# A recommendation model on one core: x of chunks 2 to 5 turned at other places, weight splits in smaller pieces

**Profiler page.** The page is one execution under the profiler, slowest core; times in us unless marked ns, Lnnn a source line. Parts: engine busy times, 40 slices in busy tenths (PEclk is TensorE's granted clock), DMA queues, the critical chain, the costliest instruction groups (busy, mean ns, idle before and its releaser), DMA issues.

```text
span 504.6 us, 6670 instructions
## 1 busy us (share of the span) xinstructions
PE 469.7 (93%) x2503; PEld 403.2 (80%) x2503; DVE 362.8 (72%) x431; ACT 245.6 (49%) x361; POOL 252.6 (50%) x213
## 2 busy tenths in 40 slices
PE   2997967968989999999999999999999999999996
PEld 2975845767778888888788888888888888888986
DVE  5358845869777787779686898696775978767651
ACT  1277513845564457444644465544735465444320
POOL 6777877878878886878067834884000000000000
PEclk9999979899989999999999999999999999999997
DMA  8982344054563444544344443534343344324000
GB/s 309 323 268 56 91 115 127 5 141 113 140 170 97 115 126 130 125 125 119 116 123 112 107 141 107 143 96 128 90 133 108 96 122 122 108 79 141 23 0 2
DMA packets 37079, 60.41 MB, mean 120 GB/s; under 512 B 7058, under 2 KB 10770, under 8 KB 37047
## 3 DMA queue, kind: packets, MB, share of 16 engines
q1 hardware_dynamic: 30391, 58.16, 36.2%
q0 software_dynamic: 6656, 1.82, 6.0%
HBM read 55.00 MB, written 4.96 MB: 119 GB/s over the span
## 4 chain that ended last, share of the span: by engine, by line
PE 75%; DMA 7%; DVE 6%; ACT 5%; issue 4%; SPq 2%; DVEq 0%; ACTq 0%
PE psA L413 8%; PE psA L414 8%; PE psB L421 8%; PE psB L416 8%; PE psA L420 8%; PE psB L415 8%; PE psO L440 6%; PE psO L443 6%; PE psO L442 6%; DMA R<-XD 3%; DVE Qb L765 3%; PE psX L391 2%; DMA XD<-X 2%; PE psA L367 2%; ACT QHb L581 2%
## 5 line engine op out<-in xcount | busy, mean ns | idle before, releaser
L345 POOL DMA_INDIRECT E<-in_table,idx x208 | 252.3, 1213 | 94.7 <-issue 62.1
L765 DVE TENSOR_TENSOR Qb<-R,S 117x1024 f32<-117x1024 f32 x93 | 113.3, 1218 | 37.7 <-PE psB L421 20.8
L581 ACT CAST QHb<-Qb 117x1024 fp32r<-117x1024 f32 x95 | 99.9, 1051 | 77.2 <-DVE Qb L765 75.9
L771 DVE TENSOR_TENSOR QLb<-Qb,QHb 117x1024 fp32r<-117x1024 f32 x95 | 115.7, 1225 | 23.5 <-ACT QHb L581 23.2
L413 PE MATMUL psA<-QHb,AH 117*128 117x512 f32 x192 | 77.5, 404 | 11.3 <-ACT QHb L581 10.0
L420 PE MATMUL psA<-QLb,AH 117*128 117x512 f32 x192 | 76.1, 396 | 0.0
L414 PE MATMUL psA<-QHb,AL 117*128 117x512 f32 x192 | 76.0, 396 | 0.0
L416 PE MATMUL psB<-QHb,BL 117*128 117x512 f32 x192 | 75.8, 395 | 0.0
L415 PE MATMUL psB<-QHb,BH 117*128 117x512 f32 x192 | 75.8, 395 | 0.0
L421 PE MATMUL psB<-QLb,BH 117*128 117x512 f32 x192 | 75.6, 394 | 0.0
L587 ACT ACTIVATE A<-psO,shift,scale 128x256 f32<-128x256 f32 x56 | 31.4, 563 | 63.1 <-PE psO L443 63.0
(11 more groups left out here) (141 smaller groups left out, 759.9 us busy)
## 6 DMA issues: line engine op xcount, KB each, us to landing
R<-XD SPq DMA_DIRECT2D x93, 234.0 KB
S<-XD SPq DMA_DIRECT2D x62, 234.0 KB
XD<-X SPq DMA_DIRECT2D x31, 156.0 KB
R<-XD SPq DMA_DIRECT2D x62, 78.0 KB
E<-in_table,idx POOLq DMA_INDIRECT x208
w1raw<-in_w1c SPq DMA_DIRECT2D x3, 832.0 KB, 11.6
d1raw<-in_W SPq DMA_DIRECT2D x1, 2048.0 KB, 21.7
d2raw<-in_W SPq DMA_DIRECT2D x1, 2048.0 KB, 27.6
```

The source lines that it names most:

```text
L345: pool.indirect_dma_start(E[p][:, ND + f, :], None, table, bass.IndirectOffsetOnAxis(ap=idx[:, t, f:f + 1], axis=0), element_offset=f * V ...
L581: copy(grouped(c, g, QHb, QHs)[:, :, :], grouped(c, g, Qb, Qs)[:, :, :]).then_inc(qh_done, 1)
L765: tt(grouped(c, g, Qb, Qs)[:, :, :], R[u][:, :].rearrange("p (a x) -> p a x", a=1).broadcast_to([KR, w, CW]), S[c % 2][:, 0:w, :], ALU.mul ...
L771: tt(grouped(c, g, QLb, QLs)[:, :, :], grouped(c, g, Qb, Qs)[:, :, :], grouped(c, g, QHb, QHs)[:, :, :].bitcast(fp32), ALU.subtract).then_ ...
```

**Old kernel.**

| | before |
|---|---|
| time, median of 3 runs (lowest to highest) | 508.12 us (506.86 to 508.86) |
| the profiled execution's own time | 506.42 us |
| its span | 504.6 us |
| TensorE products busy | 469.7 us, 93% |
| VectorE busy | 362.8 us, 72% |
| ScalarE busy | 245.6 us, 49% |
| GpSimd busy | 252.6 us, 50% |
| gathers (L345) | 208, mean 1213 ns, 62.1 us idle before them by issue |
| products of L415, 117x512 | 192, mean 395 ns |
| mean granted clock | 0.978 |

**Task.**

```python
linear_logits = dense_x @ dense_W + dense_b + lin_emb[fld, discrete_x].sum(axis=1)
x_embeds = emb_W[fld, discrete_x]
h = jnp.concatenate([x_embeds.reshape(x_embeds.shape[0], -1), dense_x], axis=1)
h = relu(bn(h @ W1 + b1)); h = relu(bn(h @ W2 + b2)); h = relu(bn(h @ W3 + b3))   # 1024, 512, 256 wide
dnn_logits = h @ Wout + bout
x0 = jnp.concatenate([x_embeds, dense_x[:, :, None] * dense_proj], axis=1)
xj = x0
for W in (cin_W0, cin_W1, cin_W2):          # 128 filters each
    cin_out = jnp.einsum('bcd,bnd,fcn->bfd', xj, x0, W)
    p_list.append(cin_out.sum(axis=-1))
    xj = cin_out
cin_logits = jnp.concatenate(p_list, axis=1) @ cin_out_W + cin_out_b
return linear_logits + dnn_logits + cin_logits
```

**Patch.** x of chunks 2, 3 and 4 is turned at other steps (the table `late`), and ScalarE copies chunk 2's x ahead of dense tile 0's spreading. Two of W1's four k-tiles are split in the set-up as before, the other two later; W2 is split in four pieces in place of two, W3 in one, at the steps in HIGHS (ScalarE) and LOWS (VectorE). Tile 1's spreading moves from step 2 of chunk 3 to its steps 0 and 5, and its dense transposition from step 5 to 4. The filling products before the pair transposition are 5 of 256 columns in place of 4 of 512. The first products wait for the low half of B only where they use it.

```diff
@@ -54,7 +54,7 @@
 NOUT = len(OUTS)
 NC = NPAIR * NCH
 LEAD = 3
-WARM = 4
+WARM = 5
 JOIN = 3
 HALVES = [slice(0, 4), slice(4, KT)]
 
@@ -62,11 +62,11 @@
 def slots():
 
     jobs = {(n, k): [] for n in range(NC) for k in range(KT)}
-    late = {2: (0, 5), 3: (1, 2), 4: (3, 4), 5: (3, 6), 6: (4, 1)}
+    late = {2: (0, 2), 3: (1, 0), 4: (3, 3), 5: (3, 6), 6: (4, 1)}
     for n in range(2, NC):
         jobs[late.get(n, (n - LEAD, 5))].append(("xt", n))
     for t in range(NT):
-        early = {0: (1, 0), 1: (3, 5)}
+        early = {0: (1, 0), 1: (3, 4)}
         jobs[early.get(t) or ((4 * t - 1, 3) if t % 2 == 0 else (4 * t - 3, 6))].append(("dn", t))
     cost = {1: 11 * K1 // K1, 2: 3 * K1, 3: 3 * K2}
     pause = 20
@@ -87,9 +87,11 @@
 
 
 JOBS = slots()
-SPREAD = {(3, 2) if t == 1 else (4 * t - 3, 3): t for t in range(1, NT)}
-HIGHS = {(2, 3): 0, (2, 6): 1, (3, 1): 2}
-LOWS = {(3, 0): 0, (3, 1): 1, (3, 2): 2}
+SPREAD = {(3, 0) if t == 1 else (4 * t - 3, 3): t for t in range(1, NT)}
+HIGHS = {(0, 4): [(1, 2)], (0, 6): [(1, 3)], (1, 3): [(2, 0)], (1, 6): [(2, 1)],
+         (2, 3): [(2, 2)], (2, 6): [(2, 3)], (3, 0): [(3, 0)]}
+LOWS = {(3, 0): [(1, 2), (1, 3), (2, 0), (2, 1)], (3, 4): [(2, 2), (2, 3), (3, 0)]}
+EARLYK = 2
 PIECES = [(1, 0, K1 // 2), (1, K1 // 2, K1 // 2), (2, 0, K2)]
 
 
@@ -368,12 +370,12 @@
                 if (n + 1) % TB == 0 or n + 1 == N:
                     last.then_inc(t_ps, 1)
             for _ in range(WARM):
-                mm(psX[:, :], w1raw[:, 0, :], w1raw[:, 0:DG, :], start=True, stop=True)
+                mm(psX[:, 0:PW], w1raw[:, 0, :], w1raw[:, 0:2, :], start=True, stop=True)
             pe.wait_ge(id_in, 16)
 
             def turned_pairs():
                 pe.wait_ge(g_done, 1)
-                pe.wait_ge(wl_done[0], 2 * K0)
+                pe.wait_ge(wl_done[0], 2 * EARLYK)
                 for k in range(KT):
                     last = nc.tensor.transpose(psO[k // 4][0:KR, k % 4 * P:(k % 4 + 1) * P], G[:, k, :], ident[:, :])
                     if k in (3, KT - 1):
@@ -408,11 +410,13 @@
                 c, g = n % NCH, k // 2 if k < KT - 1 else "s"
                 return [psA[c % 2], psB[c % 2]] + [grouped(c, g, *q)[:, k % 2, :] for q in ((QHb, QHs), (QLb, QLs))]
 
-            def high_products(n, k):
+            def high_products(n, k, ready=None):
                 a, b, h, l = operands(n, k)
                 mm(a[:, :], AH[:, k, :], h, start=k == 0, stop=False)
                 mm(a[:, :], AL[:, k, :], h, start=False, stop=False)
                 mm(b[:, :], BH[:, k, :], h, start=k == 0, stop=False)
+                if ready is not None:
+                    pe.wait_ge(ready, 2)
                 mm(b[:, :], BL[:, k, :], h, start=False, stop=False)
 
             def low_products(n, k):
@@ -427,7 +431,7 @@
                 o = OUTS.index((n, m))
                 wh, wl, xh, xl = {1: (W1H, W1L, A0H, A0L), 2: (W2H, W2L, A1H, A1L), 3: (W3H, W3L, A2H, A2L)}[n]
                 if m == 0:
-                    pe.wait_ge(wl_done[n - 1], (2 * K0, 2, 1)[n - 1])
+                    pe.wait_ge(wl_done[n - 1], (2 * EARLYK + K0 - EARLYK, K1 // 2, 1)[n - 1])
                     if n == 1:
                         pe.wait_ge(in_l, 4 * i + 4)
                     else:
@@ -451,10 +455,10 @@
             pe.wait_ge(ef_dve, 2)
             direct(S1, psD)
             x_transpose(1)
-            pe.wait_ge(a_lo, 1)
-            pe.wait_ge(bt_lo, 2)
+            pe.wait_ge(a_lo, 2)
+            pe.wait_ge(bt_hi, 2)
             pe.wait_ge(first_hi, 1)
-            high_products(0, 0)
+            high_products(0, 0, bt_lo)
             pe.wait_ge(ef_dve, 3)
             direct(S3, psO[0])
             pe.wait_ge(first_lo, 1)
@@ -534,21 +538,17 @@
             first_weights(1)
             act.wait_ge(t_ps, 3)
             square(copy, 2).then_inc(t2_act, 1)
-            first_weights(2)
-            first_weights(3)
 
             def high_pairs():
                 for j, ks in enumerate(HALVES):
                     act.wait_ge(bt_ps, j + 1)
                     copy(BH[:, ks, :], psO[j][0:KR, 0:(ks.stop - ks.start) * P]).then_inc(bt_hi, 1)
 
-            def high_weights(n):
-                act.wait_ge(d_in[max(n, 1)], 16)
-                if n < 2:
-                    k = slice(n * K2, (n + 1) * K2)
-                    copy(W2H[:, k, :], d2raw[:, k, :]).then_inc(wh_done[1], 1)
-                else:
-                    copy(W3H[:, :, :], d3raw[:, :, :]).then_inc(wh_done[2], 1)
+            def high_weights(n, j):
+                act.wait_ge(d_in[n - 1], 16)
+                k = {1: slice(j, j + 1), 2: slice(2 * j, 2 * j + 2), 3: slice(0, K2)}[n]
+                raw, high = {1: (d1raw, W1H), 2: (d2raw, W2H), 3: (d3raw, W3H)}[n]
+                copy(high[:, k, :], raw[:, k, :]).then_inc(wh_done[n - 1], 1)
 
             def spread_x(t, d0, nd):
                 p = t % 2
@@ -616,6 +616,7 @@
             round_high(0, 0, 1)
             spread_x(0, 2 * DG, 2 * DG)
             round_high(0, 0, 2)
+            empty_xt(2)
             spread_dnn(0)
             round_high(1, 1, 0)
             act.wait_ge(aff, 3)
@@ -635,12 +636,17 @@
                     if (n, k) in SPREAD:
                         spread_x(SPREAD[n, k], 0, DG)
                         spread_dnn(SPREAD[n, k])
-                        spread_x(SPREAD[n, k], DG, D - DG)
-                    if (n, k) in HIGHS:
-                        high_weights(HIGHS[n, k])
+                        if n != JOIN:
+                            spread_x(SPREAD[n, k], DG, D - DG)
+                    for which in HIGHS.get((n, k), ()):
+                        high_weights(*which)
                     if n == JOIN and k == KT - 1:
                         copy_sum(n)
+                    if n == JOIN and k == 5:
+                        spread_x(1, DG, D - DG)
                     for kind, *which in JOBS[n, k]:
+                        if (n, kind) == (0, "xt"):
+                            continue
                         if n == JOIN and kind == "out" and which[1:] in ([1, 3], [1, 4]):
                             round_high(n + 1, n + 1, 0 if which[2] == 3 else "s")
                         run[kind](*which)
@@ -712,14 +718,13 @@
             for j, ks in enumerate(HALVES):
                 dve.wait_ge(a_hi, j + 1)
                 tt(AL[:, ks, :], pair_weights(j), AH[:, ks, :].bitcast(fp32), ALU.subtract).then_inc(a_lo, 1)
-            for q in range(2 * K0):
-                if q == 2 * K0 - 2:
-                    dve.wait_ge(t_ps, 4)
-                    square(copy, 3).then_inc(t2_dve, 1)
+            for q in range(2 * EARLYK):
                 dve.wait_ge(w1_ps, q + 1)
                 cols = slice(q % 2 * CW, (q % 2 + 1) * CW)
                 tt(W1L[:, q // 2, cols], d1raw[:, q // 2, cols], psO[q % 2][:, :],
                    ALU.subtract).then_inc(wl_done[0], 1)
+            dve.wait_ge(t_ps, 4)
+            square(copy, 3).then_inc(t2_dve, 1)
             dve.wait_ge(t2_dve, 2)
             dve.wait_ge(t2_act, 2)
             dve.wait_ge(taken, 1)
@@ -743,14 +748,11 @@
             dve.wait_ge(wrap_done, 1)
             copy(turned(S3)[:, :, :, 0:2], bass.AP(E[0], TOP * SW, [[EW * SW, P], [1, DG], [SW, N], [SW, 2]])).then_inc(ef_dve, 1)
 
-            def low_weights(n):
-                if n < 2:
-                    k = slice(n * K2, (n + 1) * K2)
-                    dve.wait_ge(wh_done[1], n + 1)
-                    tt(W2L[:, k, :], d2raw[:, k, :], W2H[:, k, :].bitcast(fp32), ALU.subtract).then_inc(wl_done[1], 1)
-                else:
-                    dve.wait_ge(wh_done[2], 1)
-                    tt(W3L[:, :, :], d3raw[:, :, :], W3H[:, :, :].bitcast(fp32), ALU.subtract).then_inc(wl_done[2], 1)
+            def low_weights(n, j):
+                dve.wait_ge(wh_done[n - 1], j + 1)
+                k = {1: slice(j, j + 1), 2: slice(2 * j, 2 * j + 2), 3: slice(0, K2)}[n]
+                raw, high, low = {1: (d1raw, W1H, W1L), 2: (d2raw, W2H, W2L), 3: (d3raw, W3H, W3L)}[n]
+                tt(low[:, k, :], raw[:, k, :], high[:, k, :].bitcast(fp32), ALU.subtract).then_inc(wl_done[n - 1], 1)
 
             def multiply(n, c, g):
                 if g == 0:
@@ -848,9 +850,9 @@
                             low_activations(which[0], piece, layer, m0, mt)
                     if kind == "out" and which[1:] == [3, K3 - 1] and which[0] + 1 < NPAIR:
                         dnn_sum(which[0])
-                if n == JOIN and k == 2:
+                if n == JOIN and k == 3:
                     linear_sum(1)
-                if k == 3 and n == 0 or k == 3 and n % NG == 3 and n // NG + 3 < NT:
+                if k == 3 and n == 0 or k == 5 and n == JOIN or k == 3 and n % NG == 3 and JOIN < n and n // NG + 3 < NT:
                     t = 2 if n == 0 else n // NG + 3
                     dve.wait_ge(ed_done, t - 1)
                     dve.wait_ge(ex_done, 2 * t - 2)
@@ -859,7 +861,8 @@
```

(3 more changed lines are left out.)

**Outcome.** The kernel now needs 3.2% less time.

The changed kernel takes 491.32 us (median of 4 runs, 490.92 to 492.02) against 508.18 us (506.86 to 508.86). The ratio is 0.968, with a 95% interval of 0.9652 to 0.9708: 16.9 us less. The profiled execution took 492.02 us, with a span of 490.2 us. (The title names chunks 2 to 5; the step at which x is turned differs for chunks 2, 3 and 4, and is the same for chunk 5.)

The account below looks back on a forecast made before the run. TensorE was taken to set the time once chunk 0 has begun, busy 469.7 of 504.6 us. Terms 4.5 + 3.5 + 4 + 2.5 + 2.5 = 17 us, less 2 us given back, led to 493 us, range 488 to 499.

Parts of the forecast that it names:

- its x gains as much: Chunk 3's x: copied earlier by as much as chunk 2's, which was to come some 8 us earlier.
- Holes of 4.5 and 3.5 us and some 4 us of low clock: TensorE before chunks 2 and 3: both holes close, and about 20 products behind them each save some 0.2 us.
- The set-up, 2.5 us: Set-up: half of W1's splits leave the path, VectorE's pair sums start earlier; at most 3.2 us, estimated 2.5.
- The wait before the first layer's outputs, 2.5 of its 2.92 us: TensorE before layer 1's outputs: moved weight splits and dense tile 1 taken before the last ones close most of it.
- The 2 us taken off: Given back: VectorE needs nearly a chunk's time per chunk's factors, and field rows come no earlier; 2 us.
- the second cause: Field rows come no earlier: 52 gathers end near 114 us, about when chunk 5 will ask for them.
- The way to the slower side: VectorE's weight passes delay chunk 4's factors, gathers then stall ScalarE with the clock low; about 512 us, slower 0.02.

**Why the prediction was right.**

**The main cause is ScalarE's copy of x of chunks 2 and 3, which had stood too late in its list.** With only x of these two chunks turned and copied early the old kernel took 494.98 us in place of 507.79 us, 12.8 of the 16.9 us measured. With all of the change but that, it took 502.87 us, and both holes before these chunks were back. Each engine takes its list in order, so in the old kernel the finished x of chunk 2 waited from 55.5 us to 61 us behind roundings of chunk 1, and x of chunk 3 from 62.9 to 76.7 us behind roundings that themselves waited for chunk 2's late factors. From the copy to the multiplication of the first factors it was 8.5 us in the old kernel (61.02 to 69.50 us for chunk 2), most of it the transfer out and back, and TensorE ran dry before they came.

The copy of chunk 2's x now runs 11.2 us earlier, the multiplication only 8.6 us (60.94 us): the transfer out, started right behind the read-back of chunk 1, took 4.6 us in place of 2.1. Of chunk 3 the forecast said only that its x gains as much. In the old kernel its copy stood behind roundings of chunk 2's late factors, so part of its delay was a consequence of the first; how much was not tried. The Trainium skill ("TensorE: Matmul & The Clock Gate", section "Architectural detail: the array is 16× 32×32, not 1× 128×128") says that ScalarE and VectorE are strictly first in, first out; the wait of 8.78 us on ScalarE, with a finished x behind it for 7.9 us, agrees.

**Holes of 4.5 and 3.5 us and some 4 us of low clock: right, with the reason given.** 12 us were put on them and 12.8 measured. Moving ScalarE's copies alone, with TensorE's turning left in place, gave 9.9 us (497.85 us). The granted clock was 0.54 and 0.50 behind the two holes and is 1.00 in chunks 2 and 3 now. The 4 us were near: 23 products behind the holes (71.94 to 76.27 and 87.56 to 93.24 us) took 10.0 us from start to start; at the 0.23 us apiece of the full clock they would take 5.3, so the clock cost about 4.7 us by this estimate. The Trainium skill (the same page, section "Part 1: The HAM clock gate (the "warmup" mystery)") gives two levels, 1.2 and 2.4 GHz, and the lower one to an array that was idle; the trace agrees behind these two holes.

**The set-up, 2.5 us: right.** Chunk 0's first product came 2.63 us earlier. With the shorter set-up alone the old kernel took 504.27 us against 507.79 us, an interval of 1.7 to 5.4 us.

**The wait before the first layer's outputs, 2.5 of its 2.92 us: right that it goes, too high in size.** Tile 1 is taken before the last weight splits, and 0.69 us of another wait are left. But the net worth was less than 2.5 us. By the medians, 16.9 us less 12.8 (only x moved in the old kernel) and 3.5 (only its set-up shortened) leave 0.6 us; the 4.9 us gained with all of the change but the early x, less the same 3.5, leave 1.4. The traces agree: against the old kernel with only x moved, the first output comes 3.98 us earlier (92.84 to 88.86 us), of which 2.25 are the earlier start of chunk 0 (43.74 to 41.49 us), so 1.7 us belong to the weight pieces and tile 1's places. Half of that is paid back at chunk 4, which waits 1.61 us (before: 0.74), as VectorE comes to chunk 4's first factors at 94.86 us straight from its list, where in the old kernel it had waited 2.97 us for their transfer. What the forecast did not price is that two more W1 passes (2.35 us) come into the same stretch of VectorE's list. With tile 1's places in chunk 3 put back and all else changed, the wait was 5.55 us, the kernel took 494.59 us against 491.32 us, and chunk 4 began 3.3 us later: much of what the new places save only makes up for the added passes.

**The 2 us taken off for VectorE's time and for field rows that come no earlier: not seen in the medians, and wrong in the second cause.** Without them the sum was 17 us, and 16.9 were measured. VectorE was indeed near its limit (busy 8.83 of 9.40 us from 64.6 to 74.0 us), but only 0.81 and 0.30 us of waits for factors are left in chunks 2 and 3. The gathers of the third tile did end late, at 120.1 us in the changed kernel (119.16 + 0.94 us) against 113.7 us before, but ScalarE spread that tile at 126.36 us, right behind other work and without a wait for it. What the trace shows given back behind chunk 4's start lies in the x chain of chunk 6. The chain of waits of the changed kernel there:

```profile
110.10 0.58 ACT X L572
110.70 3.34 DMA XD<-X
...
115.76 4.19 DMA R<-XD
...
126.36 0.82 ACT EX L559 x2
```

TensorE's wait at the end of it is 4.93 us, against 3.22 us before, where the transfer out took 2.02 us. Whether the change has a part in this is not shown: the wait is 3.36 to 5.53 us in the one profile of each of the five other variants, and 5.30 us in the one with ScalarE's copies moved alone, which has neither the weight pieces nor tile 1's places. The trace's 14.4 us understate the gain of 16.9 us by the medians: the profiled execution of before (506.42 us) was faster than the four runs behind its median, and that of the changed kernel (492.02 us) was its slowest.

So 15 us were forecast and 16.9 measured. That it came so near has some luck in it: the wait before the outputs was worth 1 to 2 us less than its term, and the 2 us taken off were not lost. The way to the slower side, VectorE's passes pushing back chunk 4's factors and then a stall on the gathers, showed only its first half, 0.87 us at chunk 4.

**What to carry to other kernels.**

A small copy that starts a long transfer belongs in its engine's list where its input is ready, ahead of work that waits for another engine; compare when its input was ready with when it ran; the difference is how far its place in the list held it up (here 5.5 and 13.9 us, ahead of holes of 4.49 and 3.52 us). A hole in TensorE's work is worth more than its length when the clock falls behind it: here two holes of 8 us in sum, once closed, gave 12.8. When passes are moved off one path, look at what stands behind them in the list where they land.

**What the runs showed of the hardware that was not expected.**

The same transfer of x out to memory (156 KB, chunk 6) took 2.02 to 2.03 us in three of the seven traces and 3.34 to 3.96 us in the other four, and TensorE's wait behind it went with it: 3.22, 3.36 and 3.88 us in the first three, 4.93 to 5.53 us in the four. Chunk 2's transfer out, too, took 4.6 us in the changed kernel, where it started right behind the read-back of chunk 1, against 2.1 us in the old one. Why chunk 6's takes longer in some traces was not tried.

The clock does not follow from a wait's length alone. Before the first outputs TensorE waited 2.92 us in the old kernel and 2.94 us in the one with x moved alone, each time behind the same transposition. Behind it the granted clock was 1.00 in the first (105.2 to 107.2 us, 0.28 us for a product of 256 columns) and 0.50 in the second (92.8 to 94.8 us, 0.41 us).
